# A graph network layer on one Trainium2 core: the last layer in column tiles with x added transposed, the first steps reordered, and node halves four groups behind in place of five

## Chip, cores, metric

The kernel runs on one core of one Trainium2 chip. The metric is device time in microseconds for one launch, the median of three runs. The profile is of one execution, taken by the hardware profiler; its engines are called PE (TensorE, matmuls; PEld its weight loads), DVE (VectorE), ACT (ScalarE), POOL (GpSimd) and SP (SyncE), and an engine's name with a q stands for its instruction queue.

## What is computed

100000 nodes with 64 features each, 50000 edges with 64 features each, sorted by receiver (`dst`). All is float32.

```python
def gnn(nodes, edges, We1, be1, We2, be2, Wn1, bn1, Wn2, bn2, senders, receivers):
    edge_in = concatenate([edges, nodes[receivers], nodes[senders]], axis=-1)   # 50000 x 192
    h = relu(edge_in @ We1 + be1)                                               # 50000 x 128
    new_edges = h @ We2 + be2                                                   # 50000 x 64
    agg = segment_sum(new_edges, receivers, num_segments=nodes.shape[0])
    node_in = concatenate([agg, nodes], axis=-1)                                # 100000 x 128
    h2 = relu(node_in @ Wn1 + bn1)
    return h2 @ Wn2 + bn2                                                       # 100000 x 64

out = layernorm(x + gnn(x, edge_attr, ..., src, dst))                           # eps 1e-5, no scale or shift
```

## The kernel before

Edges go in 98 groups of 512 (U = 4 tiles of 128), nodes in 98 halves of 1024 rows (two sets of 512, called w = 0 and 1 below). A step i of the loops treats a pair: groups 2i and 2i + 1, which the code tells apart by s = 0 and 1; "even group" and "odd group" below are these. Each engine has its own program, and semaphores order them. TensorE's order is written out by hand in `step` (L820): in the same pass an edge group and, LAG = 5 groups behind, a node half.

Edge group. GpSimd gathers sender rows (and, for even groups, receiver rows) of x by indirect DMA (`gather_group`, L598). For odd groups receivers come from contiguous windows of x (`load_receivers`, `load_places` on SyncE), which ScalarE and VectorE split into a high and a low part (`halve_receivers` L1043, `make_receivers_low` L1326) and TensorE picks by a one-hot product (L722). TensorE turns the gathered rows (L710, L712; odd groups L731), ScalarE copies them out of PSUM (L931, L932; odd L938, L939), TensorE applies the first layer (L753, L759; odd L739 to L741), ScalarE the relu (L950, L947), TensorE the second layer already multiplied with Wn1 (L771, into `ps_msg`), VectorE adds the bias (`make_rec`, L1185), and ScalarE's queue stores the 512 messages to DRAM (`store_rec`).

Node half. SyncE loads for each of the 8 blocks of 128 nodes the window of up to 128 messages that fall into it (`load_windows`, L470) and the nodes' own rows (`load_x`, L380 into `xt`). VectorE makes the one-hot of message to node (L1310). TensorE turns x (`turn_x`, L780), ScalarE copies it (`node_t`, L977), TensorE applies the x part of Wn1 in row tiles (`hide_x`, L790) and adds the messages (`add_messages`, L814, first for w = 0, then for w = 1), ScalarE applies the relu (L983), TensorE the last layer (`new_nodes`, L798): here the hidden values are the weights and Wn2 is what streams, so that nodes come out on partitions. VectorE adds x (L1259), then the bias (L1263), takes mean and variance (L1267, L1274) and normalizes (L1283, L1286, L1294, with ScalarE's square root L998 between); ScalarE's queue stores the result.

Of the last layer, w = 0 ran at the end of a step and w = 1 in the next one, behind the turning of the next group. A plan, made first on VectorE and TensorE (L1137 to L1247), says where each block's messages begin; all engines read its verdict (`choose`) before their loops. Where the verdict is bad, a general path runs; with these inputs it doesn't.

## Time and profile before

| | us |
|---|---|
| median of 3 runs | 926.75 (926.65 to 930.25) |
| profiled execution, device time | 929.51 |
| its span, first to last instruction | 927.7 |
| PE busy | 882.0 (95%) |
| DVE busy | 775.8 (84%) |
| POOL busy | 612.0 (66%) |
| ACT busy | 448.3 (48%) |

Mean granted TensorE clock 0.988 of full speed; the DMA engines moved 195.24 MB. The chain that ended last is PE for 89% of the span. Shares are averages over the span: the start, the long middle in which one pair is like the next, and the end have to be read apart. Matmuls are pipelined, so the duration in a row overlaps the next one; what an instruction takes in the stream is from its start to the start of the next.

### The profile page before, as it was taken

How to read it: one execution, taken by the hardware profiler on the slowest of the kernel's cores; microseconds unless marked ns; L12 is line 12 of the kernel's file. 1: busy time of each engine (PE TensorE's matmuls, PEld its weight loads, DVE VectorE, ACT ScalarE, POOL GpSimd, SP SyncE). 2: the span in 40 equal slices, each digit the busy share in tenths (PEclk: the TensorE clock that was granted, in tenths of full speed). 3: DMA queues.
4: the chain of work that ended last, by engine and by line, in shares of the span. 5: the costliest groups of instructions: out<-in, count | busy, mean ns of one | idle time of the engine just before them, and what ended most of it. 6: DMA issues, size and time to landing. Idle time of an engine off the chain costs nothing.

```text
span 927.7 us, 30171 instructions
## 1 busy us (share of the span) xinstructions
PE 882.0 (95%) x7789; PEld 792.2 (85%) x7789; DVE 775.8 (84%) x2818; ACT 448.3 (48%) x888; POOL 612.0 (66%) x604
## 2 busy tenths in 40 slices
PE   2769999999999999999999999999999999999995
PEld 1558999899899899899899899899899899899985
DVE  7225888898888888898898898898898888888887
ACT  1224555555555554554555555555555555555432
POOL 6576767767767767767767767777777767767300
PEclk9978999999999999999999999999999999999998
DMA  4475889989989989999989989998989988999863
GB/s 82 122 178 132 220 223 232 227 220 233 226 223 228 230 222 226 230 220 227 229 221 225 232 222 224 234 221 220 236 223 222 232 224 215 236 221 228 198 158 97
DMA packets 384826, 195.24 MB, mean 210 GB/s; under 512 B 186378, under 2 KB 362562, under 8 KB 384802
## 3 DMA queue, kind: packets, MB, share of 16 engines
q1 hardware_dynamic: 253447, 110.84, 50.8%
q10 hardware_dynamic: 112538, 64.83, 23.1%
q0 software_dynamic: 18816, 19.31, 11.0%
q8 instruction: 9, 0.15, 0.1%
q14 instruction: 16, 0.12, 0.0%
HBM read 143.04 MB, written 51.80 MB: 210 GB/s over the span
## 4 chain that ended last, share of the span: by engine, by line
PE 89%; DVE 5%; issue 2%; SPq 1%; DMA 1%; ACT 1%; ACTq 0%; DVEq 0%
PE ps_nh L814 19%; PE ps_new L798 17%; PE ps_nh L790 10%; PE ps_msg L771 9%; PE ps_s L722 7%; PE ps_eh L739 5%; PE ps_node L780 4%; PE ps_eh L759 3%; PE ps_eh L753 3%; PE ps_er L731 2%; PE ps_er L710 2%; PE ps_s L753 2%; PE ps_eh L741 1%; PE ps_eh L740 1%; PE ps_s L712 1%
## 5 line engine op out<-in xcount | busy, mean ns | idle before, releaser
L606 POOL DMA_INDIRECT edge_recv<-in_x,gather_ids x196 | 198.6, 1013 | 135.8 <-PE ps_s L712 86.6
L610 POOL DMA_INDIRECT sender<-in_x,gather_ids x196 | 213.3, 1088 | 59.7 <-issue 46.9
L615 POOL DMA_INDIRECT edge_recv<-in_x,gather_ids x196 | 198.1, 1011 | 60.6 <-issue 60.6
L814 PE MATMUL ps_nh<-onehot,windows 128*128 128x128 f32 x1568 | 216.3, 281 | 0.0
L814 PEld LDWEIGHTS ps_nh<-onehot,windows 128*128 128x128 f32 x1568 | 189.9, 192 | 11.9
L798 PE MATMUL ps_new<-wn_sb,nhid 128*128 128x64 f32 x1568 | 196.7, 269 | 0.9 <-ACT nhid L983 0.3
L983 ACT ACTIVATE nhid<-ps_nh,bn_c 128x512 f32<-128x512 f32 x196 | 134.3, 687 | 130.3 <-PE ps_nh L814 126.1
L798 PEld LDWEIGHTS ps_new<-wn_sb,nhid 128*128 128x128 f32 x1568 | 190.3, 192 | 1.9 <-ACT nhid L983 1.8
L1259 DVE TENSOR_TENSOR y<-ps_new,xt 128x512 f32<-128x512 f32 x98 | 67.2, 686 | 64.6 <-PE ps_new L798 64.5
L1310 DVE TENSOR_TENSOR onehot<-place,in_block 128x1024 f32<-128x1024 f32 x98 | 119.6, 1220 | 0.0
L790 PEld LDWEIGHTS ps_nh<-node_t,wn_xx 64*128 64x128 f32 x1568 | 95.6, 188 | 22.1 <-issue 17.5
L790 PE MATMUL ps_nh<-node_t,wn_xx 64*128 64x128 f32 x1568 | 109.4, 279 | 3.4 <-ACT node_t L977 3.4
L1267 DVE BATCH_NORM_STATS2 stats<-y 128x6 f32<-128x64 f32 x784 | 108.9, 212 | 3.3
L771 PE MATMUL ps_msg<-we2n,ehid 128*128 128x128 f32 x784 | 105.9, 279 | 4.4 <-ACT ehid L950 2.8
L771 PEld LDWEIGHTS ps_msg<-we2n,ehid 128*128 128x128 f32 x784 | 97.0, 195 | 6.3 <-ACT ehid L950 3.6
L1185 DVE TENSOR_TENSOR rec<-ps_msg,be2n_b 128x512 f32<-128x512 f32 x98 | 67.0, 683 | 22.0 <-PE ps_msg L771 21.9
L1274 DVE BATCH_NORM_AGGREGATE meanvar<-stats 128x2 f32<-128x6 f32 x784 | 63.1, 153 | 18.4 <-DVE stats L1267 11.9
L1320 DVE TENSOR_SCALAR pick<-rel_b,spot 128x512 fp32r<-128x512 f32 x147 | 68.6, 520 | 11.3 <-PE ps_er L731 6.6
L722 PE MATMUL ps_s<-pick,xparts 128*128 128x128 f32 x588 | 77.8, 284 | 0.2 <-DVE xparts L1326 0.2
L977 ACT ACTIVATE node_t<-ps_node 128x512 f32<-128x512 f32 x98 | 58.5, 597 | 39.1 <-PE ps_node L780 26.7
L1294 DVE TENSOR_TENSOR res<-res,rstd 128x512 f32<-128x512 f32 (+1 forms) x99 | 67.9, 687 | 10.2
L722 PEld LDWEIGHTS ps_s<-pick,xparts 128*128 128x128 f32 x588 | 72.1, 198 | 0.5 <-issue 0.5
(127 smaller groups left out, 1187.9 us busy)
## 6 DMA issues: line engine op xcount, KB each, us to landing
windows<-messages SPq DMA_DIRECT2D x784, 65.0 KB
messages<-rec ACTq DMA_DIRECT2D x97, 260.0 KB
xt<-in_x SPq DMA_DIRECT2D x195, 128.0 KB
out<-res ACTq DMA_DIRECT2D x97, 256.0 KB
xwin<-in_x SPq DMA_DIRECT2D x196, 96.0 KB
rel_b<-rels SPq DMA_DIRECT2D x49, 256.0 KB
edge_recv<-in_edge_attr ACTq DMA_DIRECT2D x97, 128.0 KB
edge_recv<-in_x,gather_ids POOLq DMA_INDIRECT x392
```

The lines of the kernel that those rows point to most:

```text
L606: pool.indirect_dma_start(out=edge_recv[:, s, u, D:2 * D], out_offset=None, in_=x, in_offset=bass.IndirectOffsetOnAxis(ap=gather_ids[:, s, ...
L610: pool.indirect_dma_start(out=sender[:, s, u * D:(u + 1) * D], out_offset=None, in_=x, in_offset=bass.IndirectOffsetOnAxis(ap=gather_ids[: ...
L615: pool.indirect_dma_start(out=edge_recv[:, s, u, D:2 * D], out_offset=None, in_=x, in_offset=bass.IndirectOffsetOnAxis(ap=gather_ids[:, s, ...
L722: pe.matmul(ps_s[:, u * P:(u + 1) * P], xparts[:, u, k, :], pick[:, k, u * P:(u + 1) * P], start=(k == 0), stop=(k == SPAN - 1))
L771: mm = pe.matmul(ps_msg[0:n, u * H:(u + 1) * H], ehid[:, s, u * P:u * P + n], we2n[:, :], start=True, stop=True)
L790: pe.matmul(ps_nh2[w][:, u * P:(u + 1) * P], wn1_xx[w * D:(w + 1) * D, :], node_t[w * D:(w + 1) * D, u * P:(u + 1) * P], start=(u == 0), s ...
L798: mm = pe.matmul(ps_new[:, (w * U + u) * D:(w * U + u + 1) * D], nhid[:, w, u * P:(u + 1) * P], wn2_sb[:, :], start=True, stop=True)
L814: mm = pe.matmul(ps_nh2[w][:, :].rearrange("p (u b r) -> p b u r", u=U, b=U)[:, b, :, :], windows[:, 1 - s, U * w + b, 0:H], onehot[:, 1 - ...
L983: act.activation(nhid[:, w, :], ps_nh2[w][:, :], ACT.Relu, bias=bn1_c[:, 0:1]).then_inc(n_relu, 1)
L1267: st = dve.bn_stats(stats[:, u, :], by_row[:, u, :])
L1310: dve.tensor_tensor(onehot[:, slot, :, :], place[:, :].unsqueeze(1).to_broadcast([P, BLOCKS, P]), in_block[:, slot, :].unsqueeze(2).to_bro ...
L1320: pk = dve.tensor_scalar(pick[:, k, :], rel_b[:, :], spot[:, k:k + 1], None, ALU.is_equal)
```

## The change

- The last layer (`new_nodes`) swaps its operands: Wn2 (64 columns) is the weight, the hidden values stream, 128 columns at a time. w = 0 writes partitions 0 to 63 of `ps_msg`, w = 1 partitions 64 to 127, so the array is used as two column tiles. It runs once per half, for both w, in the step after the adds, behind the turning of that step's group and after `make_rec` of the group before (it shares `ps_msg` with the messages).
- The result is transposed there. VectorE adds the bias (now one value per partition) and x in one instruction (`sum_nodes`, with `node_t`, which is x transposed and now has two slots), TensorE turns the sum back (`turn_back`, 4 transposes into `ps_new`, between the messages and the second add), and the statistics and the normalization read `ps_new` (PSUM). The two additions in rows go.
- Statistics, square root and normalization of a half run one step later (h - 2 in place of h - 1).
- LAG is 4; each half's windows are loaded one group sooner after its messages are stored. In SyncE's loop x comes before the windows. Window and x slots swap parity.
- First steps: group 0 is turned, hidden and sent through the second layer before the plan is read, with the plan's two sums on TensorE put in between; the receivers' windows and places of the first pair are loaded, and group 2 gathered, before the plan is read; the offsets (`rel`) are made before the id casts; groups 2 to 4 are turned one group ahead.

```diff
-    LAG = 5
-    KNOWN_GROUPS = LAG - 3
+    LAG = 4
+    KNOWN_GROUPS = LAG - 2
 ...
-        bn2_b = sb("bn2_b", [P, D])
+        bn2_c = sb("bn2_c", [P, 1])
-        node_t = sb("node_t", [P, U * P])
+        node_t = sb("node_t", [P, 2, U * P])
-        y = sb("y", [P, 2, U * D])
+        sum_t = sb("sum_t", [P, U * P])
 ...
@@ sync @@
             sp.wait_ge(rels_out, 32)
             sp.dma_start(bases_row[:, :], ...).then_inc(bases_in, 16)
+            load_places(0)
             sp.wait_ge(bases_in, 16)
+            load_receivers(0)
             sp.wait_ge(starts_made, 1)
 ...
-                load_places(0)
-                load_receivers(0)
                 def step(i):
 ...
-                            sp.wait_ge(rec_out[1], 16 * (i - 1) + ...)
-                            sp.wait_ge(rec_out[0], 16 * i)
+                        if load_next:
+                            load_x(h + 1, 1 - s, ...)
+                            sp.wait_ge(rec_out[s], 16 * i + ...)
                         if load_next:
-                            load_windows(h + 1, first, s, ...)
+                            load_windows(h + 1, first, 1 - s, ...)
                         if has_edges(i + 1):
                             if s == 0:
                                 load_places(i + 1)
                             else:
                                 load_receivers(i + 1)
-                        if load_next:
-                            load_x(h + 1, s, ...)
@@ gpsimd @@
             gather_group(0, 0, True)
             gather_group(0, 1, False)
+            gather_group(1, 0, True)
@@ tensor @@
             pe.wait_ge(we2_ready, 1)
-            plan_sum()
 ...
-            def new_nodes(h, w, first):
-                pe.wait_ge(n_relu, 2 * h + w + 1)
-                if w == 0 and not first:
-                    pe.wait_ge(n_added, h)
+            def new_nodes(h):
+                pe.wait_ge(n_relu, 2 * h + 2)
                 for u in range(U):
-                    mm = pe.matmul(ps_new[:, (w * U + u) * D:(w * U + u + 1) * D],
-                                   nhid[:, w, u * P:(u + 1) * P], wn2_sb[:, :], start=True, stop=True)
+                    for w in range(2):
+                        mm = pe.matmul(ps_msg[w * D:(w + 1) * D, u * P:(u + 1) * P], wn2_sb[:, :],
+                                       nhid[:, w, u * P:(u + 1) * P], start=True, stop=True)
                 mm.then_inc(n_new, 1)
+
+            def turn_back(h, first):
+                pe.wait_ge(n_summed, h + 1)
+                if not first:
+                    pe.wait_ge(n_centered, h)
+                for u in range(U):
+                    t = pe.transpose(ps_new[:, u * P:(u + 1) * P], sum_t[:, u * P:(u + 1) * P], ident[:, :])
+                t.then_inc(n_back, 1)
 ...
+            turn_edges(0, 0)
+            plan_sum()
+            hide_edges(0, 0)
+            faults_sum()
+            message_edges(0, 0)
 ...
+                def turned_ahead(i, s):
+                    return isinstance(i, int) and 1 < 2 * i + s <= LAG
 ...
                 def step(i):
                     for s in range(2):
 ...
+                        if edges_too and not turned_ahead(i, s):
+                            turn_group(i, s)
                         if has_half(i, s, -1):
-                            new_nodes(h - 1, 1, False)
+                            pe.wait_ge(rec_made, 2 * i + s if edges_too else EG)
+                            new_nodes(h - 1)
                         if nodes_too:
-                            turn_x(h, 1 - s, first)
+                            turn_x(h, s, first)
                         if edges_too and s == 0:
                             hide_edges(i, s)
                         elif edges_too:
                             hide_picked(i)
                         if nodes_too:
-                            hide_x(h, first)
+                            hide_x(h, s, first)
                             add_messages(i, s, 0)
+                        if turned_ahead(i + s, 1 - s):
+                            turn_group(i + s, 1 - s)
                         if edges_too:
+                            if has_half(i, s, -1):
+                                pe.wait_ge(n_summed, h)
                             message_edges(i, s)
+                        if has_half(i, s, -1):
+                            turn_back(h - 1, half_is(i, s, 1))
                         if nodes_too:
                             add_messages(i, s, 1)
-                            new_nodes(h, 0, first)
@@ scalar, step @@
                         if nodes_too:
-                            copy_nodes(h, first)
+                            copy_nodes(h, s, ...)
+                        if has_half(i, s, -2):
+                            root_nodes(h - 2, half_is(i, s, 2))
 ...
-                        if has_half(i, s, -1):
-                            root_nodes(h - 1, half_is(i, s, 1))
@@ vector @@
-            def add_nodes(h, slot, first):
 ...
+            def sum_nodes(h, slot, first):
+                dve.wait_ge(n_new, h + 1)
+                dve.wait_ge(node_copied, h + 1)
+                if not first:
+                    dve.wait_ge(n_back, h)
+                dve.scalar_tensor_tensor(out=sum_t[:, :], in0=ps_msg[:, :], scalar=bn2_c[:, 0:1], in1=node_t[:, slot, :],
+                                         op0=ALU.add, op1=ALU.add).then_inc(n_summed, 1)
+
+            def node_stats(h, first):
+                dve.wait_ge(n_back, h + 1)
                 for u in range(2 * U):
-                    st = dve.bn_stats(stats[:, u, :], by_row[:, u, :])
+                    st = dve.bn_stats(stats[:, u, :], ps_new[:, u * D:(u + 1) * D])
 ...
                         if has_edges(i):
                             note_receivers(i, s)
+                        if has_half(i, s, -2):
+                            node_stats(h - 2, half_is(i, s, 2))
                         if has_half(i, s, -1):
-                            add_nodes(h - 1, s, half_is(i, s, 1))
+                            sum_nodes(h - 1, 1 - s, half_is(i, s, 1))
                         if s == 0 and has_edges(i):
                             make_receivers_low(i)
                         if s == 1 and has_edges(i + 1):
                             make_picks(i + 1)
-                        if has_half(i, s, -1):
-                            norm_nodes(h - 1, s, i - 3)
+                        if has_half(i, s, -2):
+                            norm_nodes(h - 2, s, i - 3)
                         if has_half(i, s, 1):
-                            make_onehots(h + 1, s, i - 2)
+                            make_onehots(h + 1, 1 - s, i - 2 + s)
                         if has_edges(i):
                             make_rec(i, s)
```

## Rows read from the trace of the kernel before

**Rows 1.** Busy us of PE, PEld, DVE, ACT, POOL; granted clock; DMA share; GB/s.

```profile
400.00:500.00 100.00, 100.00 (x900) 90.54 (x899) 87.68 (x322) 51.18 (x101) 71.73 (x70) 1.00 0.92 227
```

**Rows 2.** Timeline of TensorE over one pair: start us, us, line, output<-inputs.

```profile
456.41 1.54 PE L722 MATMUL ps_s<-pick,xparts 128*128 128x128 f32 x12
...
461.10 1.16 PE L790 MATMUL ps_nh<-node_t,wn_xx 64*128 64x128 f32 x16
...
462.20 1.16 PE L814 MATMUL ps_nh<-onehot,windows 128*128 128x128 f32 x8
...
463.19 1.06 PE L771 MATMUL ps_msg<-we2n,ehid 128*128 128x128 f32 x8
...
464.08 1.06 PE L814 MATMUL ps_nh<-onehot,windows 128*128 128x128 f32 x8
...
464.98 1.00 PE L798 MATMUL ps_new<-wn_sb,nhid 128*128 128x64 f32 x8
...
465.82 0.61 PE L710 MATMUL ps_er<-ident,edge_recv 128*128 128x128 f32 x4
...
466.48 1.00 PE L798 MATMUL ps_new<-wn_sb,nhid 128*128 128x64 f32 x8
...
467.32 0.61 PE L780 MATMUL ps_node<-ident,xt 128*128 128x128 f32 x4
...
467.76 0.67 PE L753 MATMUL ps_eh<-edge_recv_t,we_er 128*128 128x256 f32 x2
...
469.35 1.06 PE L790 MATMUL ps_nh<-node_t,wn_xx 64*128 64x128 f32 x16
...
470.33 1.16 PE L814 MATMUL ps_nh<-onehot,windows 128*128 128x128 f32 x8
...
473.12 1.00 PE L798 MATMUL ps_new<-wn_sb,nhid 128*128 128x64 f32 x8
...
473.93 1.54 PE L722 MATMUL ps_s<-pick,xparts 128*128 128x128 f32 x12
...
475.76 1.00 PE L798 MATMUL ps_new<-wn_sb,nhid 128*128 128x64 f32 x8
...
476.60 0.61 PE L780 MATMUL ps_node<-ident,xt 128*128 128x128 f32 x4
...
477.10 1.13 PE L739 MATMUL ps_eh<-edge_recv_t,we_es 128*128 128x512 f32 x2
```

**Rows 3.** Same timeline, ScalarE between the last add and L753.

```profile
465.18 0.69 ACT L983 ACTIVATE nhid<-ps_nh,bn_c 128x512 f32<-128x512 f32 x1 [1.02 <-PE ps_nh L814]
...
466.08 0.85 ACT L1043 ACTIVATE xparts<-xwin 128x768 fp32r<-128x768 f32 x1
...
467.09 0.59 ACT L932 ACTIVATE edge_recv_t<-ps_er 128x512 f32<-128x512 f32 x1
```

**Rows 4.** Waits of sync's own queue, 400 to 500 us: total, times, longest.

```profile
SPq L468 <- PE ps_nh L814: 0.8, 4, 0.2
```

**Rows 5.** Groups by line, VectorE: busy, mean ns, idle before.

```profile
L1259 DVE TENSOR_TENSOR y<-ps_new,xt 128x512 f32<-128x512 f32 x98 | 67.2, 686 | 64.6 <-PE ps_new L798 64.5
...
L1263 DVE TENSOR_TENSOR y<-y,bn_b 128x512 f32<-128x512 f32 x98 | 67.8, 692 | 3.4
```

**Rows 6.** Timeline of the start: GpSimd once, TensorE twice; waits in brackets.

```profile
27.04 0.94 POOL L606 DMA_INDIRECT edge_recv<-in_x,gather_ids  x1 [3.83 <-PE ps_s L712]
...
58.95 1.08 PE L710 MATMUL ps_er<-ident,edge_recv 128*128 128x128 f32 x4 [3.67 <-issue]
...
79.92 0.61 PE L710 MATMUL ps_er<-ident,edge_recv 128*128 128x128 f32 x4
```

**Rows 7.** Timeline of the end, TensorE.

```profile
885.57 2.05 PE L798 MATMUL ps_new<-wn_sb,nhid 128*128 128x64 f32 x16
...
888.74 1.16 PE L790 MATMUL ps_nh<-node_t,wn_xx 64*128 64x128 f32 x16 [0.69 <-ACT node_t L977]
...
895.14 1.16 PE L790 MATMUL ps_nh<-node_t,wn_xx 64*128 64x128 f32 x16 [0.69 <-ACT node_t L977]
```

More of the change, by code:

```diff
@@ L442, in _, with load_receivers, load_places @@
             sp.dma_start(rels, rel[ODD:IDS, :, :].rearrange("q u p -> q (u p)")).then_inc(rels_out, 16)
+            def load_receivers(i):
+                _, base = nc.values_load_multi_w_load_instructions(
+                    bases_row[0:1, bass.ds(i * U, U)], engines=[mybir.EngineType.SP],
+                    min_val=0, max_val=N - XWIN, skip_runtime_bounds_check_because="they are kept under it")
+                if not is_first(i):
+                    sp.wait_ge(xhigh_made, i)
+                    sp.wait_ge(xlow_made, i)
+                    sp.sem_inc(sp_passed, 1)
+                for u in range(U):
+                    sp.dma_start(xwin[:, u, :, :].rearrange("p k d -> p (k d)"),
+                                 x[bass.ds(base[u], XWIN), :].rearrange("(p k) d -> p (k d)", k=SPAN))\
+                      .then_inc(xwin_in, 16)
+            def load_places(i):
+                if not is_first(i):
+                    sp.wait_ge(pick_made, i)
+                sp.dma_start(rel_b[:, :], rels[bass.ds(i, 1), :].to_broadcast([P, GROUP])).then_inc(rel_in, 16)
             sp.wait_ge(rels_out, 32)
@@ L474, in load_x @@
                     if reused:
[L475 removed]
+                        sp.wait_ge(n_turned, h - 1)
                     load_x_of_half(sp, h, slot)
[L479 to L499 removed]
                 def step(i):
@@ L626, in gather @@
                     gather_group(i, 1, False)
-                with pool.Fori(1, EPAIRS) as i:
+                with pool.Fori(2, EPAIRS) as i:
                     gather(i)
@@ L637, in gather @@
                         gather_group(i, s, True)
-                with pool.Fori(1, EPAIRS) as i:
+                with pool.Fori(2, EPAIRS) as i:
                     gather(i)
@@ L782, in turn_x, with hide_x @@
                 t.then_inc(n_turned, 1)
-            def hide_x(h, first):
+            def hide_x(h, slot, first):
                 pe.wait_ge(node_copied, h + 1)
@@ L890, in node_halves @@
                             mm.then_inc(n_hidden, 1)
-                        for w in range(2):
-                            new_nodes(h, w, is_first(i) and s == 0)
+                        if not (is_first(i) and s == 0):
+                            pe.wait_ge(n_summed, h)
+                        new_nodes(h)
+                        turn_back(h, is_first(i) and s == 0)
                 pairs(pe, 0, NPAIRS // 2, node_halves)
@@ L1079, in step @@
                             halve_receivers(i + 1)
-                fast_pairs(act, step, ahead=1, behind=1)
+                fast_pairs(act, step, ahead=1, behind=2)
                 for h in range(2 * LAST - LAG, NPAIRS):
@@ L1204, in _ @@
                .then_inc(rels_made, 1)
+            dve.tensor_copy(id_rows_f[0:ODD, :, :], id_rows[0:ODD, :, :]).then_inc(ids_moved, 1)
+            for e in range(2):
+                dve.tensor_copy(id_rows_f[ODD:IDS, e, :].rearrange("q (p u) -> q u p", u=U),
+                                id_rows[ODD:IDS, e, :].rearrange("q (u p) -> q u p", u=U)).then_inc(ids_moved, 1)
             dve.wait_ge(plan_counted, 1)
@@ L1288, in norm_nodes @@
                 dve.wait_ge(n_rstd, h + 1)
[L1290 to L1296 removed]
+                halves = ((0, 1), (1, 2)) if is_last(h) else ((0, 2),)
+                for w, v in halves:
+                    part = result[:, :, w:v, :]
+                    dve.tensor_tensor(part, part, rstd[:, :].rearrange("p (u w) -> p u w", u=U)[:, :, w:v].unsqueeze(3)
+                                      .to_broadcast([P, U, v - w, D]), ALU.mult).then_inc(n_normed, 1)
             def fast():
@@ L1401, in node_halves @@
                     for s in range(2):
-                        add_nodes(2 * i + s, s, is_first(i) and s == 0)
+                        sum_nodes(2 * i + s, s, is_first(i) and s == 0)
+                        node_stats(2 * i + s, is_first(i) and s == 0)
                         norm_nodes(2 * i + s, s, i)
```

159 lines of the change are left out of this document (68 added, 91 removed).

## The prediction, before the changed kernel was run

> **What bounds the kernel now.** I read the table of stretches first, then the timeline of TensorE over one pair of edge groups, then ScalarE's and the DMA queue's own rows at the same place, and last the two ends of the run. From 400 to 500 us TensorE is busy for 100.00 us of 100.00, VectorE for 87.68, ScalarE for 51.18, the DMA engines for 0.92, and the granted clock is 1.00, the 2.4 GHz level [rows 1]. The pick of receivers starts at 456.41 and again at 473.93, so a pair (two groups and two node halves) takes 17.52 us [rows 2]. TensorE has no gap in it: what a pair takes is the sum of TensorE's instructions in order, and what matters of the change is what it does to that sum and whether TensorE still finds everything ready.
>
> How close the others are: in the even group (L710) the last add of a half ends at 464.98, and the edge layer (L753) starts at 467.76, 2.78 us later [rows 2]. In the same time ScalarE does the second relu of that half (465.18), halves the receivers (466.08) and copies the turned edges (467.09, for 0.59, to 467.68) [rows 3]. That is one chain without a pause, begun by the same add, and it is done 0.08 us before L753. So TensorE and ScalarE arrive together there, and a shorter TensorE alone gains nothing at that place. The sync engine's queue waits 0.8 us in 100 us [rows 4], which is 0.14 us per pair: below about 17.4 us it would be the bound.
>
> **The last layer (L798).** Removed: per pair four runs of 4 matmuls (each counts twice in the rows), 464.98 to 465.82 (0.84), 466.48 to 467.32 (0.84), 473.12 to 473.93 (0.81) and 475.76 to 476.60 (0.84), together 3.33 us [rows 2]. They have 64 moving columns and load 128 columns of weights each. Added: per half one run of 8 matmuls with 64 weight columns and 128 moving ones, in two column tiles of the array. No row shows column tiles. If two tiles run side by side, 8 are worth 4 full ones: L771 does 4 full ones from 463.19 to 464.08, 0.89. If they don't, 8 in a row are 1.78. The nearest row is L790, which runs 8 half-height matmuls in row tiles, also in pairs: 1.10 (461.10 to 462.20) where a full matmul stands before it, 0.98 (469.35 to 470.33) where row tiles do; and the L814 behind it takes 0.99, against 0.90 for the next one (464.08 to 464.98) [rows 2]. I take 1.10 and keep 0.89 and 1.78 + 0.12 + 0.09, about 2.0, as the ends; the 0.09 on the way back stays in the range.
>
> The Trainium skill (TensorEngine Tiling (Array Packing), Key Properties) says that changing the tiling mode drains TensorE, which speaks against two more changes of mode per half. The rows agree in kind, with 0.12 into and 0.09 out of row tiles. The same page (Theoretical Speedup) puts two tiles at up to twice the speed; by that alone the run would take 0.89, and the sum would be that of rival (a).
>
> **Turning back.** New: 4 transposes per half (turn_back). Four of L780 take 0.44 (467.32 to 467.76) and 0.50 (476.60 to 477.10) [rows 2]; taken 0.45, ends 0.40 and 0.60. They stand between the messages and the second add on TensorE, with nothing beside them: + 0.90 per pair in full.
>
> **What the new order does to TensorE's waits.** Both halves of the last layer now come in the next group, behind its turning. In the odd group TensorE went from the add (473.12) to L739 (477.10) in 3.98. Now: turning 1.83 (473.93 to 475.76), the layer 1.10, L780 0.50, together 3.43; the relu (0.89 after the add by the even group's rows, 465.18 + 0.69 - 464.98) is ready within the turning, and so are ScalarE's copies. Gain 0.55. In the even group turning lasts only 0.66 (465.82 to 466.48), so the layer waits for the relu until 0.97; with 1.10 and 0.44 TensorE would be at L753 after 2.51, but ScalarE's chain of 2.78 is unchanged, since relu, halving and copies keep their order. Gain 0 [rows 2, 3]. So a pair costs 17.52 - 0.55 + 0.90 = 17.87, + 0.35. By 0.89 it is + 0.14; by 2.0 the even group is at L753 after 3.41 (+ 0.63), the odd one after 4.33 (+ 0.35), and a pair costs + 1.88.
>
> The new waits of TensorE: the layer waits for make_rec of the group before, since it writes ps_msg. That lies before turn_back (0.45), an add (0.90) and the turning, for which VectorE needs one instruction of 0.69 or so: covered by over 1 us. The messages wait for the new addition (sum_nodes): TensorE has L780, L753 to L759 (467.76 to 469.35, 1.59), L790 and L814 in between, over 4 us. What would be queued behind either is the whole next group, so each microsecond late costs one.
>
> **VectorE.** Two additions of 686 and 692 ns go, one of the same shape comes; the first of them reads PSUM, the second SBUF, so reading the statistics' input from PSUM is costed at nothing [rows 5]. That is 1.4 us per pair less on an engine that isn't the bound: gain 0. It is cover for the waits above; without it they would cost.
>
> **Loads and the lag.** A half's windows now come one group sooner after its messages are stored. In step order the store goes out in the group after the message, and the window loads are issued at the earliest when the adds of two halves before are done, which is about when the store lands. Sync's queue has the same DMAs per pair (x moved ahead of the windows, receivers and places behind), against 17.87 in place of 17.52. Costed at 0; a rival holds what it costs if late. GpSimd's gathers keep their number; in the middle nothing waits for them.
>
> **The start.** GpSimd stood 3.83 us before the gather at 27.04, waiting for the first turning, which came behind the plan. The change turns first and gathers group 2 before the plan is read, so this wait goes. Against it: the sum of faults now stands behind the first edge layer on TensorE, so the plan is read some us later, and the id casts on VectorE go back by about 1 us. TensorE's next long wait is at 58.95 (3.67 us, for the gather of group 4), the end of that same chain of gathers [rows 6]; it comes sooner by about 3 us, ends 0 and 8. From there to 79.92, where the regular rhythm starts, there were 21 us at about half speed (4 transposes 1.08 at 58.95, 0.61 at 465.82 [rows 2, 6]); now half 0 already lies in it, and the wait for copies is filled. I leave it at 21. Group 6 starts at 77 in place of 79.92: - 3. Groups 6 to 97 are 46 pairs both before and after.
>
> **The end.** Before: after 885.57 five halves alone, 6.40 each (888.74 to 895.14 [rows 7]; the pattern is there five times), and the way out to the end at 927.7: 42.1 in all, 32.0 and 10.1. After: four halves. Each: relu 0.97, layer 1.10, L780 and the wait for its copy 1.30 (0.61 and 0.69 [rows 2, 7]), L790 1.10, L814 0.99, turn_back 0.45, L814 0.90: 6.8. The last one's way out has one turning and one wait more but one addition less: 10.8. Together 38.0: - 4.1.
>
> **Sum.** 46 x 0.35 = + 16.1, start - 3, end - 4.1: + 9.0 on a span of 927.7, 936.7. The profiled execution took 929.51 for that span (1.8 around it), and the median of the runs shown is 926.75, 2.8 less: 935.7, say 936.
>
> **Rivals.** (a) Not slower: a pair of column tiles costs what one full matmul does, and changing over costs nothing: 0.89 for the 8. Then + 0.14 x 46 = + 6.4, - 3, - 4.9: 925. What decides is the run of 8: under about 1.0 us the kernel is within 0.5%, above it slower. For it: column tiles load half as many weight columns. Against: L790's 0.98 even without a change of mode. (b) Faster: the first 80 us shrink by 8 to 12, since the wait at 58.95 and the slow stretch behind it are mostly latency, and the layer runs at 0.89: 916 to 920. For it: 3.83 and 3.67 us of pure waiting in rows 6. Against: the later plan. (c) Windows come late with the shorter lag, since the queue has no slack (rows 4): 0.3 us more per pair, 950. (d) Column tiles of float32 don't overlap: + 1.88 x 46 = + 86.5, start - 3, end about + 0.3: 1010.
>
> **How the numbers follow.** Forecast 0.47 (931 to 945), (a) 0.26, (b) 0.15, (c) 0.06, (d) 0.06. A measurement of this kernel tells about 0.5% from no change, 4.6 us: 922.1 to 931.4 is the same. Faster 0.15, same 0.26, slower 0.59. The range leaves out (d) and the best of (b): 916 to 958; the forecast's own is 931 to 945.
>
> **What would show it.** In the middle: pair length 17.87; the layer's run near 1.1 us; before L753 in the even group a wait of about 0.3 us on ScalarE's copy of the edges, and about 0.3 on the relu; no wait on VectorE. Group 6's turning near 77; four halves alone of 6.8 us. Wrong, if the run of 8 takes 2 us or 0.9, if the wait before L753 isn't there, or if TensorE waits for windows (L814).

## The result, and the profile after

The changed kernel took 936.4 us (936.21 to 939.37) beside 926.7 us (925.16 to 930.25) of the kernel before on the same chip: a ratio of 1.0106, 95% interval 1.0082 to 1.013. It is slower by 1.06%. The profiled execution took 939.37 us with a span of 937.6, against 927.7 before; both profiled executions lie some 3 us above their medians. Of the four runs of experiment e8 below, the two of 954.3 and 956.3 us fell in a slower state of the chip and are left out of its time.

In the changed kernel the turnings are L712 (even) and L725 (odd), the last layer L801, turn_back L810, turn_x L783, the edge layer L756 (even) and L742 (odd), hide_x L793, the adds L831, the window's first use on VectorE (`in_block`) L1344 and make_rec L1228.

The table of stretches, columns as in [rows 1]:

```profile
400.00:500.00 100.00, 97.63 (x940) 83.95 (x940) 77.92 (x302) 50.60 (x104) 72.95 (x68) 1.00 0.91 221
```

TensorE was busy for 100.00 us of this stretch before and is for 97.63 now, at the same granted clock of 1.00. It waits, which it did not do before. One pair of TensorE without a late window, the answer to [rows 2]:

```profile
461.92 1.53 PE L725 MATMUL ps_s<-pick,xparts 128*128 128x128 f32 x12
...
463.84 1.09 PE L801 MATMUL ps_msg<-nhid,wn_sb 128*64 128x128 f32 x16
464.87 0.66 PE L783 MATMUL ps_node<-ident,xt 128*128 128x128 f32 x4
465.36 1.02 PE L742 MATMUL ps_eh<-edge_recv_t,we_es 128*128 128x512 f32 x2
...
466.79 1.16 PE L793 MATMUL ps_nh<-node_t,wn_xx 64*128 64x128 f32 x16
...
469.77 0.60 PE L810 MATMUL ps_new<-ident,sum_t 128*128 128x128 f32 x4
470.20 1.06 PE L831 MATMUL ps_nh<-onehot,windows 128*128 128x128 f32 x8
471.10 0.60 PE L712 MATMUL ps_er<-ident,edge_recv 128*128 128x128 f32 x4
...
472.04 1.09 PE L801 MATMUL ps_msg<-nhid,wn_sb 128*64 128x128 f32 x16
473.06 0.66 PE L783 MATMUL ps_node<-ident,xt 128*128 128x128 f32 x4
473.88 0.70 PE L756 MATMUL ps_eh<-edge_recv_t,we_er 128*128 128x256 f32 x2 [0.16 <-ACT edge_recv_t L970]
...
478.80 1.06 PE L831 MATMUL ps_nh<-onehot,windows 128*128 128x128 f32 x8
479.61 1.54 PE L725 MATMUL ps_s<-pick,xparts 128*128 128x128 f32 x12
```

From start to start: the run of 8 column-tile matmuls takes 1.03 and 1.02, turn_back 0.43. From the end of the adds to the edge layer it is 3.44 in the odd group (461.92 to 465.36) and 2.78 in the even one (471.10 to 473.88). ScalarE's chain there is the one of [rows 3], and as long:

```profile
471.30 0.69 ACT L1023 ACTIVATE nhid<-ps_nh,bn_c 128x512 f32<-128x512 f32 x1 [1.54 <-PE ps_nh L831]
...
472.22 0.84 ACT L1086 ACTIVATE xparts<-xwin 128x768 fp32r<-128x768 f32 x1
...
473.23 0.59 ACT L970 ACTIVATE edge_recv_t<-ps_er 128x512 f32<-128x512 f32 x1
```

An undisturbed pair is thus 17.69. Taken as steps from turning to turning, the usual (median) even step went from 8.11 to 8.50 and the usual odd one from 9.41 to 9.18: + 0.16 a pair. But where one odd step of 45 (from group 7 on) was late before, 16 are now, by up to 3.04 and by 13.3 us together. The waits between 100 and 880 us (total, times, longest) say for what:

```profile
DVE in_block L1344 <- DMA windows<-messages: 94.3, 41, 4.7
...
SPq L512 <- DMA messages<-rec: 19.6, 21, 2.8
...
PE ps_msg L801 <- DVE rec L1228: 10.3, 13, 1.6
```

None of these three stood there before. VectorE waits for the windows; since it works in order, make_rec behind that comes late, and with it TensorE's last layer, which shares the bank with the messages. The longest such step, in the timeline:

```profile
316.09 0.17 DVE L1344 TENSOR_TENSOR in_block<-windows,half_base 128x8 f32<-128x8 f32 x1 [4.44 <-DMA windows<-messages]
...
318.32 1.77 PE L801 MATMUL ps_msg<-nhid,wn_sb 128*64 128x128 f32 x16 [1.36 <-DVE rec L1228]
```

At the ends, the answers to [rows 6] (the wait at 58.95 and group 6 at 79.92) and [rows 7] (a half alone, 6.40):

```profile
53.45 0.63 PE L712 MATMUL ps_er<-ident,edge_recv 128*128 128x128 f32 x4 [2.90 <-issue]
...
72.91 0.60 PE L712 MATMUL ps_er<-ident,edge_recv 128*128 128x128 f32 x4
...
898.20 1.06 PE L831 MATMUL ps_nh<-onehot,windows 128*128 128x128 f32 x8
...
906.95 1.09 PE L801 MATMUL ps_msg<-nhid,wn_sb 128*64 128x128 f32 x16 [0.87 <-ACT nhid L1023]
...
913.77 1.09 PE L801 MATMUL ps_msg<-nhid,wn_sb 128*64 128x128 f32 x16 [0.87 <-ACT nhid L1023]
```

Group 6 comes 7.0 us sooner, and a half alone takes 6.82; from the end of the last add beside an edge group (898.20 and 0.9 for its stream, 899.1) to the end it is 38.5 in place of 42.1. The account: start - 7.0, 46 pairs by 0.16 + 7.4, late steps + 13.3, end - 3.6, together + 10.1; the span grew by 9.9.

### The profile page after: what moved, and what is told of

Its sections match the earlier page's. It is cut to its first block, busy times and chain, and to the rows that moved or that the text cites. A ratio compares the mean times of both kernels' runs of the same rounds, so it can differ in the third digit from the quotient of the medians.

```text
span 937.6 us, 30710 instructions
## 1 busy us (share of the span) xinstructions
PE 871.3 (93%) x8181; PEld 745.2 (79%) x8181; DVE 706.6 (75%) x2720; ACT 437.4 (47%) x888; POOL 638.0 (68%) x604
## 4 chain that ended last, share of the span: by engine, by line
PE 48%; SPq 20%; issue 12%; DMA 10%; ACT 4%; DVE 3%; ACTq 2%; DVEq 0%
PE ps_nh L831 12%; SPq L492 11%; PE ps_nh L793 6%; DMA windows<-messages 6%; PE ps_msg L774 5%; PE ps_msg L801 4%; DMA messages<-rec 4%; PE ps_eh L742 3%; PE ps_s L725 3%; SPq L380 3%; PE ps_new L810 3%; SPq L454 3%; PE ps_node L783 2%; PE ps_eh L756 2%; PE ps_eh L762 2%
## 5 line engine op out<-in xcount | busy, mean ns | idle before, releaser
L603 POOL DMA_INDIRECT edge_recv<-in_x,gather_ids x196 | 207.8, 1060 | 122.6 <-ACT gather_ids L943 76.2
L612 POOL DMA_INDIRECT edge_recv<-in_x,gather_ids x196 | 217.2, 1108 | 62.1 <-issue 61.4
L607 POOL DMA_INDIRECT sender<-in_x,gather_ids x196 | 210.9, 1076 | 59.7 <-issue 59.1
L831 PE MATMUL ps_nh<-onehot,windows 128*128 128x128 f32 x1568 | 217.1, 281 | 0.0
L831 PEld LDWEIGHTS ps_nh<-onehot,windows 128*128 128x128 f32 x1568 | 190.1, 191 | 11.9
L801 PE MATMUL ps_msg<-nhid,wn_sb 128*64 128x128 f32 x1568 | 107.9, 280 | 22.0 <-DVE rec L1228 11.3
L801 PEld LDWEIGHTS ps_msg<-nhid,wn_sb 128*64 128x64 f32 x1568 | 84.4, 137 | 42.8 <-issue 24.9
L1308 DVE BATCH_NORM_STATS2 stats<-ps_new 128x6 f32<-128x64 f32 x784 | 111.8, 213 | 1.4 <-PE ps_new L810 1.4
L793 PEld LDWEIGHTS ps_nh<-node_t,wn_xx 64*128 64x128 f32 x1568 | 95.4, 188 | 21.0 <-issue 17.3
L793 PE MATMUL ps_nh<-node_t,wn_xx 64*128 64x128 f32 x1568 | 109.1, 279 | 2.7 <-ACT node_t L1017 2.7
L1344 DVE TENSOR_TENSOR in_block<-windows,half_base 128x8 f32<-128x8 f32 x98 | 16.2, 165 | 123.8 <-DMA windows<-messages 116.1
L1302 DVE SCALAR_TENSOR_TENSOR sum_t<-ps_msg,bn_c,node_t 128x512 f32<-128x512 f32 x98 | 72.8, 742 | 33.4 <-PE ps_msg L801 27.6
L1228 DVE TENSOR_TENSOR rec<-ps_msg,be2n_b 128x512 f32<-128x512 f32 x98 | 67.2, 686 | 20.4 <-PE ps_msg L774 17.5
L725 PE MATMUL ps_s<-pick,xparts 128*128 128x128 f32 x588 | 76.5, 280 | 2.8 <-issue 1.8
L725 PEld LDWEIGHTS ps_s<-pick,xparts 128*128 128x128 f32 x588 | 70.8, 195 | 3.2 <-issue 3.2
```

Of the source, the lines that this page charges most:

```text
L603: pool.indirect_dma_start(out=edge_recv[:, s, u, D:2 * D], out_offset=None, in_=x, in_offset=bass.IndirectOffsetOnAxis(ap=gather_ids[:, s, ...
L607: pool.indirect_dma_start(out=sender[:, s, u * D:(u + 1) * D], out_offset=None, in_=x, in_offset=bass.IndirectOffsetOnAxis(ap=gather_ids[: ...
L612: pool.indirect_dma_start(out=edge_recv[:, s, u, D:2 * D], out_offset=None, in_=x, in_offset=bass.IndirectOffsetOnAxis(ap=gather_ids[:, s, ...
L725: pe.matmul(ps_s[:, u * P:(u + 1) * P], xparts[:, u, k, :], pick[:, k, u * P:(u + 1) * P], start=(k == 0), stop=(k == SPAN - 1))
L793: pe.matmul(ps_nh2[w][:, u * P:(u + 1) * P], wn1_xx[w * D:(w + 1) * D, :], node_t[w * D:(w + 1) * D, slot, u * P:(u + 1) * P], start=(u == ...
L801: mm = pe.matmul(ps_msg[w * D:(w + 1) * D, u * P:(u + 1) * P], wn2_sb[:, :], nhid[:, w, u * P:(u + 1) * P], start=True, stop=True)
```

## The experiments

All times are medians in us, and the ratio is to the kernel before on the same chip, where it took 926.7 (result), 928.1 (e1 to e4), 929.3 (e7 to e10), 929.2 (e5, e6, e11) and 927.9 (e12). So kernels of different chips are better compared by their ratios than by their times. One execution of each kernel was profiled, and that profile is also cut on TensorE's timeline: start of group 6's turning, from there to the last odd turning (45 pairs and an even step), the rest; and its usual even and odd step and the sum of what odd steps were late (in e8, where most are, against the undisturbed 9.18).

| kernel | time | ratio to before (95%) | group 6 | middle | rest | even, odd | late |
|---|---|---|---|---|---|---|---|
| before | 926.7 | | 79.9 | 797.1 | 50.7 | 8.11, 9.41 | 0.5 |
| changed | 936.4 | 1.008 to 1.013 | 72.9 | 816.9 | 47.8 | 8.50, 9.18 | 13.3 |
| e1 x in one DMA | 933.7 | 1.004 to 1.011 | 72.5 | 813.0 | 47.3 | 8.50, 9.18 | 9.5 |
| e2 halving first | 943.2 | 1.010 to 1.022 | 72.8 | 823.3 | 47.2 | 8.60, 9.18 | 12.0 |
| e3 both | 951.8 | 1.021 to 1.031 | 73.7 | 829.3 | 47.4 | 8.87, 9.18 | 11.1 |
| e4 before, first steps | 924.9 | 0.995 to 0.999 | 74.7 | 797.0 | 50.8 | 8.11, 9.41 | 0.6 |
| e5 tile after tile | 963.5 | 1.034 to 1.042 | 72.6 | 839.7 | 50.1 | 8.58, 9.66 | 9.3 |
| e6 turn_back twice | 970.9 | 1.042 to 1.050 | 72.3 | 846.9 | 50.5 | 8.93, 9.62 | 3.9 |
| e7 e4 and four behind | 924.1 | 0.991 to 0.997 | 73.5 | 802.1 | 46.5 | 8.13, 9.41 | 4.2 |
| e8 halving later | 942.2 (938.6 and 945.8) | none, runs too far apart | 72.8 | 823.5 | 47.7 | 8.14, 9.18 | 34.9 |
| e9 store early | 938.7 | 1.008 to 1.015 | 77.1 | 811.7 | 48.0 | 8.65, 9.18 | 0.0 |
| e10 e1, e8, e9 | 923.2 | 0.990 to 0.996 | 80.7 | 795.3 | 48.0 | 8.33, 9.18 | 0.3 |
| e11 e10 refined | 935.6 | 1.005 to 1.010 | 73.1 | 814.3 | 47.1 | 8.75, 9.18 | 0.5 |
| e12 e11, result sooner | 912.1 | 0.981 to 0.986 | 72.3 | 790.7 | 47.3 | 8.18, 9.18 | 1.8 |

Two questions stood open: what makes the windows late (SP's full queue, or the way from a store to the load of its windows), and whether the even step's 2.78 is ScalarE's chain.

**e1_x_one_dma, e2_halve_first, e3_both.** On the changed kernel: x of a half in one DMA on SP's queue; ScalarE's halving ahead of the second relu; both.

```diff
-                    load_x_of_half(sp, h, slot)
+                    sp.dma_start(xt[:, slot, :, :, :],
+                                 x[bass.ds(h * HALF, HALF), :].rearrange("(w p u) d -> p u w d", w=2, u=U))
 ...
                             relu_nodes(h, 0, first)
+                        if s == 1 and has_edges(i + 1):
+                            halve_receivers(i + 1)
 ...
                             relu_nodes(h, 1, first)
 ...
-                        if s == 1 and has_edges(i + 1):
-                            halve_receivers(i + 1)
```

> The changed kernel, but x of a half comes with one DMA in place of two, which takes about 1.3 us per pair off the sync engine's queue (17.4 us of 17.7). Theory: the odd steps of over 9.2 us (13.3 us in all) come from that queue having no slack, so that each wait for a store makes the next windows late. Then they go: about 13 us less than the changed kernel, 923 to 925. Rival: the windows are late because the stores and loads take long in busy DMA engines after the shorter lag; then the odd steps stay and the time is within 3 us of the changed kernel, 934 to 938.

> The changed kernel, but ScalarE halves the receivers before the second relu of the half, not after it. Theory: in the even step TensorE waits 0.33 us for ScalarE's chain of relu, halving and copies; with 0.84 us out of that chain the even step falls from 8.50 to about 8.2, 46 times 0.3 = 14 us, of which the sync engine's queue at about 17.4 us per pair lets through at best about 12: 924 to 934. Rival: the copy is not what L756 waits for, and the even step stays at 8.50: 935 to 938.

> Both edits, one DMA for x and halving first. Theory: neither the queue nor ScalarE's chain holds any more; a pair takes 8.2 + 9.18 = about 17.4 in all steps, 46 times 0.6 less than the 17.98 of the changed kernel: 908 to 913, faster than the kernel before. Rival (both edits miss): 934 to 938.

e1's median is 2.7 us under the changed kernel's, but its eight runs go from 928.5 to 940.8, so that its time doesn't settle the question; in its profile late steps are 9.5 in place of 13.3. The queue was relieved, and what SP then did was to wait for the stores (72.1 us, against 19.6):

```profile
SPq L516 <- DMA messages<-rec: 72.1, 42, 3.4
...
DVE in_block L1348 <- DMA windows<-messages: 62.2, 28, 4.7
```

So the queue is a part, and, as far as one profile of each tells, the smaller one. e2 and e3 missed both of their expectations. e3 is slower than the changed kernel; of e2's four runs (936.3 to 946.5) one is not. In its new place the halving waits for the receivers' load, and the relu behind it, and so the last layer, with it (e2, 100 to 880 us):

```profile
ACT xparts L1086 <- DMA xwin<-in_x: 54.4, 40, 2.3
...
PE ps_msg L801 <- ACT nhid L1023: 27.4, 37, 1.6
```

They say nothing on the chain, only that this was a bad place for the halving.

**e4_before_first_steps, e7_lag4_rows.** Parts of the change alone, on the kernel before: the reordered first steps; these and `LAG = 4`, with the last layer, the addition and the order of SP's queue as before.

```diff
-    LAG = 5
-    KNOWN_GROUPS = LAG - 3
+    LAG = 4
+    KNOWN_GROUPS = LAG - 2
```

> The kernel before (rows, lag 5), with the reordered first steps of the change alone. Theory: the 7 us by which group 6 starts earlier in the changed kernel come from the first steps alone, and the middle and the end stay as before: 919 to 921. Rival: they come from half 0 lying one group earlier (lag 4), in a stretch that was slow anyway; then the first steps give about 3 us: 922 to 925.

> The kernel before with the reordered first steps and the halves four groups behind, and nothing of the column tiles: the last layer, the add, the bias and the order of SP's queue (windows ahead of x) are those of before. Theory (the distance of four alone leaves too little time between the store of a group's records and the load of its windows): VectorE waits for windows some 40 to 90 us between 100 and 880 us, SP waits for the stores, and some steps run late; from the 924.9 us with the reordered first steps, about -6 at the end for the fifth half and +10 to +15 for the late steps: 928 to 934. Rival (the column tiles, by the new order of waits around the shared bank, or x ahead of the windows in SP's queue, make the windows late): no step longer than 9.41 us, no wait of SP for a store, 916 to 920.

In e4's profile the first steps are worth 5.2 of the 7.0 us at the start; by the medians it is 0.3%, some 3 us, which is the rival's figure (the two profiled runs differ by 5.1, so the profile fits its own run). e7 shows that the shorter lag alone makes windows late where no column tile is, and even with the windows ahead of x in the queue: both waits appear, 10 odd steps are late.

```profile
DVE in_block L1330 <- DMA windows<-messages: 21.6, 21, 2.7
...
SPq L509 <- DMA messages<-rec: 15.9, 22, 2.8
```

It costs less here than in the changed kernel (4.2 us) and about as much as the fifth half alone gives back at the end (4.3), so that e7 (924.1) stands where e4 does (924.9). Its expectation held in the mechanism; the late steps were put at 10 to 15, over twice their size, and the time came out under the 928 to 934 said. It also leaves a rival open: the shorter lag alone makes 4.2 of the changed kernel's 13.3 us, and how much of the other 9 comes from x ahead of the windows in SP's queue, and how much from the shorter odd step, no run tells apart; the column tiles with five groups behind were not run.

**e9_store_early, e8_halve_later, e10_all_three.** On the changed kernel: the store of the records as soon as they are made; the halving behind the even group's copies; both, and x in one DMA.

```diff
+                        if s == 1 and edges_too:
+                            store_rec(act, i, 0)
                         if edges_too and s == 0 and not is_first(i):
                             copy_edges(i, s)
+                            halve_receivers(i)
 ...
                             relu_nodes(h, 0, first)
+                        if s == 1 and edges_too:
+                            store_rec(act, i, 1)
 ...
                             relu_nodes(h, 1, first)
 ...
-                        if s == 1 and edges_too:
-                            store_rec(act, i, 0)
-                        if s == 0 and not is_first(i) and has_edges(i - 1):
-                            store_rec(act, i - 1, 1)
 ...
-                        if s == 1 and has_edges(i + 1):
-                            halve_receivers(i + 1)
```

> The changed kernel, with the store of a group's records issued as soon as they are made (behind the first relu of the odd step, and ahead of the odd group's copies), some 3 us sooner than now; nothing else. Theory (windows are late because the store lands too late for SP, which waits 19.6 us for stores between 100 and 880 us): SP's waits for stores gone, VectorE's wait for windows down from 94 to under 40 us, the 13.3 us of late odd steps down to under 4: 924 to 928. Rival (SP's queue, issuing some 17.4 us of every pair's 17.7, sets when the windows are issued, whatever the stores do): SP's waits gone but the windows as late as now, 933 to 937.

> The changed kernel, with the halving of the receivers' rows moved behind the two copies of the even group (it stood between the second relu and these copies), on the same engine. Theory (the even group's gain was lost to ScalarE's chain of relu, halving and copies, 2.78 us, where TensorE is ready after 2.51): the even turn to the edge layer takes 2.5 to 2.55 in place of 2.78, the pair 17.4 in place of 17.68, 46 pairs -12: 924 us. Rival (the windows' loads bind on the mean and take back what the even group wins; late steps grow): even step shorter, odd steps later, 932 to 937.

> The changed kernel with three edits at once: x of a half in one DMA (1.3 us of SP's queue less a pair), the early stores, and the halving behind the even group's copies. Theory (late windows from store landing and queue, plus the halving in the even chain, are the whole of the loss): late steps gone (-13) and pair 17.4 in place of 17.68 (-12): 910 to 914. Rival (DMA engines at 91% busy make windows land late however early they are issued): 920 to 928.

e9 answers the first question as far as it is answered. SP's queue issues what it did, yet no odd step is late, and no wait of SP for a store is left. Its pair is 0.15 longer, but that isn't why: with 0.87 more, in e6 below, 3.9 us of late steps remain. VectorE still waits for windows, 45.2 us in all, but never long enough to reach TensorE. The time was missed: the odd group's store, ahead of the second relu, holds up that relu (even step 8.65), and in the first steps ScalarE waits there for records that are made late (group 6 at 77.1):

```profile
DVE in_block L1345 <- DMA windows<-messages: 45.2, 39, 2.3
...
PE ps_msg L801 <- ACT nhid L1023: 13.3, 43, 1.7
```

Why the way from the store matters so: it is part of a loop. In the changed kernel, one turn of it on four queues (timelines of VectorE, ScalarE's queue and SP's queue, and the windows that SP issued before):

```profile
478.79 4.10 SPq L492 DMA_DIRECT2D windows<-messages  x8
...
480.24 0.68 DVE L1228 TENSOR_TENSOR rec<-ps_msg,be2n_b 128x512 f32<-128x512 f32 x1
...
483.71 0.35 ACTq L414 DMA_DIRECT2D messages<-rec  x1
...
486.83 1.33 SPq L380 DMA_DIRECT2D xt<-in_x  x2
...
488.68 4.25 SPq L492 DMA_DIRECT2D windows<-messages  x8
...
496.51 0.17 DVE L1344 TENSOR_TENSOR in_block<-windows,half_base 128x8 f32<-128x8 f32 x1 [2.51 <-DMA windows<-messages]
...
497.94 0.68 DVE L1228 TENSOR_TENSOR rec<-ps_msg,be2n_b 128x512 f32<-128x512 f32 x1
```

Records, 3.5 us until ScalarE's queue issues their store, 5.0 to the first window's load, 4.25 of issuing, 3.6 until the windows are there, 1.4 of one-hots, and then the records of two groups later: 17.70. Records two groups apart are two steps apart (17.68) in any kernel, so this sum alone doesn't show that the loop binds; the waits in it do. VectorE stands 2.51 for the windows. They were not waiting for this store, though: SP issues them 0.52 behind the end of its x load (486.83 and 1.33), and no wait of SP stands between. All 21 waits of SP for a store (100 to 880 us) come one step sooner, ahead of an even half's windows, as those at 478.79, and 37 of VectorE's 41 waits for windows (the other four are of 0.5 or less) are at odd halves, whose windows SP issues 9.9 (median) behind the even half's. So store and queue stand in series. In all 16 late steps the odd half's windows follow SP's x load by 0.50 to 0.59; in 9 of them, with 7.1 of the 13.3 us, SP had waited 0.6 to 2.6 for a store just before, in the other 7 its queue was behind without that. The windows are also longer on their way there, 4.3 from the end of their issue to their use (median) against 3.3 over all: with no slack, each DMA that takes longer delays a step. Five groups behind, the same loop had three steps, 25.6 or 26.9 us. In [rows 4] SP's queue waits for no store at all, which is the slack of that third step: the first window was issued a median of 12.5 us after the end of the store's issue before, and 4.3 after the change.

The Trainium skill (DMA: Bandwidth & Descriptors, Latency and other measured facts) puts the access to HBM at 0.2 us on average and 2 us at high load, and makes it the main part of a DMA's fixed cost. The 3.6 us here from the end of the windows' issue to their use, with DMA engines busy for 0.91, are longer than either; no run here splits them into access and the rest.

e8 settles the second question and shows the first from the other side. With the halving out of the chain the even step is 8.14 in place of 8.50. The forecast had 2.51 for 2.78, 0.27 less; it is 0.36. But 28 odd steps are now late, by 34.9 us together: the pairs ask for less than loop and queue take, and the kernel didn't get faster (938.6 and, profiled, 945.8), as its rival had it and by more. The undisturbed pair of 17.32 is also under the 17.4 or so that the prediction estimates for SP's queue, so e8 doesn't tell store from queue.

```profile
DVE in_block L1343 <- DMA windows<-messages: 88.6, 36, 4.9
...
PE ps_msg L801 <- DVE rec L1227: 26.6, 24, 2.6
```

That its mean pair (18.1) is longer even than the changed kernel's (17.97) isn't explained by the loop's usual length; it stays open. e10 has all three: no late steps, 8.33 + 9.18, that is 17.51, as before the change. Its time is in its rival's range, but not for that reason: what kept it from the theory's is the start (80.7) and again the second relu.

**e11_all_refined, e12_out_sooner.** e10 with the early stores only from the fifth pair on (`soon`) and the odd group's behind the second relu; then also with the store of a half's result ahead of the two relus.

```diff
+                        if has_half(i, s, -2):
+                            store_half(h - 2, s)
                         if nodes_too:
                             relu_nodes(h, 0, first)
                             relu_nodes(h, 1, first)
                         if s == 1 and edges_too and soon(i):
                             store_rec(act, i, 1)
-                        if has_half(i, s, -2):
-                            store_half(h - 2, s)
```

> The changed kernel with x of a half in one DMA, the halving behind the even group's copies, and the stores as soon as the records are made, but the odd group's behind the second relu in place of ahead of it, and both only from the fifth pair on (in the first steps they stand where the changed kernel has them). Theory (what e10_all_three lost was a wait of ScalarE for the records ahead of the second relu, 0.2 us a pair, and the start, group 6 at 80.7 in place of 72.9): even step 8.14 to 8.2, odd 9.18, no late steps, group 6 near 73; from 923 about -8 and -7: 906 to 912. Rival (the loop from record to store to window to one-hot to record is still as long as two steps once these are shorter): late odd steps come back, 916 to 924.

> The kernel of e11_all_refined with the store of a half's result moved ahead of its step's two relus, so that only one DMA is issued on ScalarE's queue between the second relu and the even group's copies. Theory (in e11 two issues in a row there, at 467.49 and 468.04, put the copies back: the even turn to the edge layer took 3.00 us in place of 2.5, while late odd steps were gone): even step 8.14 to 8.2, odd 9.18, no late steps, group 6 near 73: 905 to 911. Rival (the loop from record to store to window to one-hot to record has no room left at 17.3 us a pair): late steps come back and it is 915 to 922.

e11 missed both expectations: start and late steps came out as the theory had them, but the even step grew to 8.75. Its ScalarE and TensorE (L716 even turning, L760 edge layer) at that place:

```profile
467.09 0.60 PE L716 MATMUL ps_er<-ident,edge_recv 128*128 128x128 f32 x4
467.29 0.69 ACT L1027 ACTIVATE nhid<-ps_nh,bn_c 128x512 f32<-128x512 f32 x1 [1.54 <-PE ps_nh L835]
467.49 0.38 ACTq L412 DMA_DIRECT2D messages<-rec  x1
468.04 0.38 ACTq L1036 DMA_DIRECT2D out<-res  x1
468.64 0.21 ACT L947 ACTIVATE gather_ids<-end_ids 128x8 int32 x1 [0.67 <-issue]
...
469.45 0.59 ACT L974 ACTIVATE edge_recv_t<-ps_er 128x512 f32<-128x512 f32 x1
...
470.09 0.70 PE L760 MATMUL ps_eh<-edge_recv_t,we_er 128*128 128x256 f32 x2 [0.38 <-ACT edge_recv_t L974]
```

The first DMA is issued while the relu runs and costs nothing; the second takes 0.55 to 0.6 of ScalarE's queue after it, with the engine idle for 0.67, and the edge layer starts 3.00 after the turning. e12 moves that one to a place where ScalarE waits anyway: 2.46 in place of 3.00.

```profile
472.81 0.60 PE L716 MATMUL ps_er<-ident,edge_recv 128*128 128x128 f32 x4
...
475.27 0.68 PE L760 MATMUL ps_eh<-edge_recv_t,we_er 128*128 128x256 f32 x2
```

It takes 912.1 us, 1.7% less than the kernel before (interval 1.5% to 1.9%) and 24 less than the changed one took on its chip, with a pair of 17.36 and 1.8 us of late steps. The expectation was 905 to 911; the median is 1 above. Against e8, whose pair is as short, e12 has both the early stores and x in one DMA, and late steps fell from 34.9 to 1.8; which of the two it needs at this length was not run.

**e5_w_outer, e6_turn_back_twice.** On the changed kernel: the last layer's matmuls first all of one column tile, then all of the other; the four transposes of turn_back done twice.

```diff
-                for u in range(U):
-                    for w in range(2):
+                for w in range(2):
+                    for u in range(U):
                         mm = pe.matmul(ps_msg[w * D:(w + 1) * D, u * P:(u + 1) * P], ...
```

> The changed kernel with the last layer's 8 matmuls in another order: first the four of one column tile, then the four of the other, in place of the two by turns. Theory (two column tiles run side by side only where neighbours in the stream are of different tiles): the run takes about 1.9 in place of 1.03, 0.8 more in an odd step and 0.5 to 0.6 in an even one (where the wait on ScalarE covers 0.27), 46 pairs +62, late steps gone (-13): 975 to 995. Rival (the order doesn't matter, the tiles overlap over several matmuls): the run still 1.0 to 1.1 and 934 to 940.

> The changed kernel with the four transposes of the turning back done twice over. Theory (TensorE's sum is on the path in full, and the loop from record to store to window to record paces only what is shorter than some 18 us a pair): a step is longer by 0.43, 46 pairs by 39.6, and the late odd steps (13.3 us) are gone: 960 to 966. Rival 1 (late windows are a matter of the DMA's load and stay): 972 to 980. Rival 2 (TensorE has slack in its waits, the loop paces all): under 945.

In e5 the run takes 1.51, start to start:

```profile
468.60 1.58 PE L801 MATMUL ps_msg<-nhid,wn_sb 128*64 128x128 f32 x16
470.11 0.66 PE L783 MATMUL ps_node<-ident,xt 128*128 128x128 f32 x4
```

So order matters, by 0.48 a run, where 0.8 was expected; the time lies between the two expectations. The Trainium skill (TensorEngine Tiling (Array Packing), Key Properties) says that different tiles can load weights and multiply in parallel; the 1.03 by turns against 1.51 one after the other agrees.

In e6 both steps grow by just 0.43 and 0.44: a transpose more is paid in full. The late steps fall to 3.9 us, not to zero, which fits longer steps giving the loop more room. The time fell between the theory's and the first rival's range.

## Why the prediction was right, and where it wasn't

The sign and the time were right (936 said, 936.4 measured), but that they agree so closely is luck. Against the sum, the pairs came out 8.7 us shorter, the start 4.0 sooner and the end 0.5 longer, and a term that the sum had at nothing took 13.3: errors that cancel to 1.1.

- **What bounds.** Right before the change: TensorE without a gap. The reading stopped at engines and queues; the loop over records, store, windows and one-hots, which runs through SP's queue, was not laid out, and that was the near bound after the change.
- **The layer.** 1.10 said, 1.03 and 1.02 measured, between the row-tile run it was taken from and the 0.89 of rival (a). Rival (d), tiles that don't overlap, fell.
- **Turning back.** 0.45 said, 0.43 measured, and in full, as e6 confirms.
- **Odd and even group.** From adds to edge layer 3.43 said and 3.44 measured; in the even group no gain, on ScalarE's chain: 2.78 said and measured, and e8 and e12 show that it is the chain. The pair came out at + 0.16 in place of + 0.35: 0.04 by turn_back, the rest mostly in two places that the text left as they were: L793 comes 1.43 behind the odd edge layer, 1.52 before (461.10 less 477.10 - 17.52, [rows 2]), and the even group's second add takes 0.81 with the pick behind it, 0.90 before. The term was 16.1 and measured 7.4.
- **Loads and the lag.** This step failed: costed at 0, measured + 13.3. The text had the store landing "about when" the loads can be issued and took that for enough; it was the sign of no slack. Rival (c) had the price (0.3 a pair; 13.3 / 46 is 0.29) at a chance of 0.06, with SP's queue as the reason. That is half of it: the queue carries the delay, but with the store's wait taken away (e9) no step is late, and with the queue relieved (e1) 9.5 us remain.
- **Cover of the new wait for make_rec.** "Covered by over 1 us" held only as long as VectorE had its windows; the wait showed at L801 (10.3 us), not at the adds, where the text looked for it.
- **The start.** - 3 said, - 7.0 measured: the 21 us behind the long wait became 19.5, and that wait ended 5.5 sooner, not 3. e4 puts 5.2 of the 7.0 on the first steps; the rest isn't split between the earlier halves and the clock, which fell to 0.61 in this stretch before the change, to 0.77 in e4 (both 60 to 80 us) and not at all after it.
- **The end.** - 4.1 said, - 3.6 measured; halves alone of 6.8 said, 6.82 measured.

## What to carry to other kernels

Before shortening a software pipeline by a stage, follow one value around its loop through memory (made, stored, landed, loaded, used, next one made), through every queue on the way and over both groups of a pair, add up its rows without their waits, and compare with the steps that will be left to it; a queue that never waits for a store can be living on the stage that is being taken away. Where the loop had no slack, a faster engine made more late steps and not a shorter time (e8); shorten the loop (here: store at once) and then the engines. On an engine that also issues DMAs, put an issue where the engine runs or waits anyway: one behind a long instruction was free, a second one was not.

## What the runs showed of the hardware

- Eight 64-column matmuls of float32 in two column tiles by turns took 1.03 us, tile after tile 1.51, and four full ones 0.89 [rows 2].
- A DMA issue on ScalarE's queue took 0.35 to 0.59, hidden under a running activation of 0.69 and paid in full behind it (0.67 idle in e11).
- The granted clock of the start, as means over its two levels of 1.2 and 2.4 GHz: 0.61 from 60 to 80 us before the change, behind a wait of TensorE of 3.67, and 1.00 after it, behind one of 2.90; in e10, whose TensorE waits three times there, for 1.03 to 2.79 us, 0.64 from 40 to 60. What the clock alone is worth in the 7.0 us was not tried, but the kernel before has runs of either kind: on the experiments' four chips 16 with a mean granted clock of 0.991 or more have a median of 926.0 us, the 34 others one of 929.4. Its profiled run is of the second kind (0.988); the changed kernel's four have 0.990 to 0.997.
